# Zero matmuls in the last block of a Householder tridiagonalisation, after the product and after the row taken ahead

## The chip, the cores and the metric

One core of one Trainium2 chip runs the whole program. The metric is device time in microseconds (us) from the start to the end of one execution. The time before is a median of 3 executions.

## What is computed

The reference applies four layers to `x` (16 x 512 x 128), each with a layer norm and a relu ahead and a residual behind. Only the first layer matters here. It builds a normalised Laplacian of the 512 x 512 adjacency matrix and takes all its eigenvectors:

```python
def _L0_gnn_ref(features, A, W1, b1, W2, b2):
    deg = jnp.sum(A, axis=0) + jnp.sum(A, axis=1) - jnp.diagonal(A)
    d_inv_sqrt = jnp.where(deg > 0, jax.lax.rsqrt(deg), 0.0)
    L = jnp.diag(deg) - A
    L_norm = d_inv_sqrt[:, None] * L * d_inv_sqrt[None, :]
    _, U = jnp.linalg.eigh(L_norm)
    agg = jnp.einsum('mn,bnd->bmd', U.T, features)
    h = jax.nn.relu(agg @ W1 + b1)
    out = h @ W2 + b2
    return jnp.einsum('nm,bmd->bnd', U, out)
```

The kernel finds the eigenvectors itself. Its first part, and the only one that the change touches, reduces the symmetric matrix to tridiagonal form by 511 Householder steps (`tridiagonalise`).

## The kernel before

`tridiagonalise` holds the 512 x 512 float32 matrix as NT = 4 tiles of 128 rows (P = 128, N = 512). One Householder step m, from 1 to 511, takes the next column x of the remaining matrix, forms its norm and the shift, multiplies the matrix by x, and makes the next column from the result. The steps depend on each other, so the time of a step is the length of the chain from one `x_ready` to the next. Block b = m//P says how many tiles are left. Blocks 0 to 2 are called wide. In block 3 (m >= TAIL = 384, the last block, 128 steps) only one tile is left, and the code takes other branches. Updates of the matrix are deferred to panels of 8 steps: `pending(m)` is the range of vector pairs not yet applied, and their effect on the product is corrected by dots with x.

Each engine has its own instruction list, in the order of the code, and waits on semaphores. There is no scheduler. What a step of the last block does, by engine:

- TensorE (PE): the norm and alpha by a matmul with x as the stationary operand (L262, waits for `x_ready`); the pair dots (L264, waits for `w_ready` of the step before); the product A x of one tile (L228); in steps with m%8 == 0 a transpose of the panel's pairs (L211); in steps with m%8 == 2 (and in step 387) the deferred update of a tile in PSUM (L217); the two dots of the reflector (L270, waits for `y_ready`); and the row taken ahead for the next step (L274, waits for `bu_ready` and `p_col_ready`). Each of these float32 matmuls is recorded as two passes, each with a weight load.
- VectorE (DVE): the close of the step before (L350 kappa, L359 w, L362 its row), the corrections by rows (L405), the reciprocal of the norm (L384, waits for the square root), then a chain of small operations on 128 x 1 operands up to y (L415, which gives `y_ready`), the scaled x and y (L446 to L449), and the next x (L487, which gives `x_ready`).
- ScalarE (ACT): the square root of the norm (L305, waits for L262), the copy of an updated tile (L296, waits for L217), and the column p (L316, waits for y, gives `p_col_ready`), in this order.

`streamed(m, count)` issues matmuls of a zero operand (128 x 128 by 128 x 512, bfloat16, tile `zero_stream`). They add zero to a PSUM bank whose content is not changed by it. In the wide blocks they stand in three places of a step, with counts from `streams(m)`. In the last block `streams` gives (0,0,0). Two helper lines matter besides:

```python
def ax_wide(m): return psum[5][:,0:P] if m<TAIL else psum[0][:,2:3]
...
ins=nc.tensor.matmul(ax_wide(m),a[:,t,TAIL:N],XG[:,t,X_:X_+1].broadcast_to([P,P if m<TAIL else 1]),...)
```

The first says where the product goes: one column of PSUM bank 0 in the last block. The second is L228: the moving operand is x, repeated 128 times in the wide blocks and once in the last.

Of the kernel before, what the change touches and what calls it, by code (L numbers as in the profile page):

```python
# [8 lines left out]
P=128  # L9
N=512  # L10
NT=N//P
# [114 lines left out]
def panel_block(p): return PANEL*p//P  # L126
def panel_lag(p): return (5,4,4,3)[panel_block(p)]
def update_from(p): return (1,1,2,2)[panel_block(p)]
# [8 lines left out]
def pending(m):  # L137

    s=[slot(q) for q in range(max(1,PANEL*version(m)),m)]
    return (min(s),max(s)+1) if s else None  # L140
def copies_of(v):

    return sum(NT-panel_block(p) for p in range(v))
def update_tile(m):

    p=m//PANEL-1
    if p<0: return None
    t=panel_block(p)+m%PANEL-update_from(p)
    return (p,t) if m%PANEL>=update_from(p) and t<NT else None
def ends_panel(m): return m>=PANEL and m%PANEL==0  # L150
# [9 lines left out]
def streams(m):  # L160

    b=m//P; kind=2 if ends_panel(m) else 3 if m>PANEL and m%PANEL==1 else 1 if update_tile(m) else 0
    if b==NT-1: return (0,0,0)
    return (1 if b<2 else 0,((3,2,9,6),(3,2,3,4),(3,2,2,5))[b][kind],2)
def still_tile(m):

    p=m//PANEL-1
    if p<0: return (NT-1,0)
    b=panel_block(p)
    if b and b==m//P: return (b-1,copies_of(p))  # L170
    return (NT-1,copies_of(p)) if b+m%PANEL-update_from(p)<NT-1 else (b,copies_of(p)+1)

def tridiagonalise(nc, sem, psum, ident, ones, below, sub, A0, A1_, V, tau, esub):

    with ExitStack() as c:
        sb1=lambda n,s: c.enter_context(nc.sbuf_tensor(n,s,F32))
        SPREAD=32; E_,X_,Y_,C_,PC_,G_=range(6); CW=G_+2*SPREAD; SLOTS=2*PANEL
        XG=sb1("vectors",[P,NT,CW]); prod=sb1("pair_products",[P,NT,2,SLOTS]); gp=sb1("norm_and_pair_parts",[P,1+2*SLOTS]); cprod=sb1("correction_products",[P,2,NT,2*SLOTS]); cor=sb1("correction",[P,2,NT])
        sq=sb1("small_products",[P,3,NT]); dp=sb1("dot_parts",[P,2]); px=sb1("A_x_col",[P,NT]); xm=sb1("x_below",[P,NT]); ym=sb1("y_below",[P,NT]); xq=sb1("x_by_shift",[P,NT]); xt=sb1("x_scaled",[P,NT]); yq=sb1("y_scaled",[P,NT]); ubh=sb1("half_bu",[P,NT])
        junk=sb1("products",[P,NT,N]); s=sb1("refl",[P,2,10]); tiny=sb1("tiny",[P,1]); dsub=sb1("delta_sub",[P,NT,N])  # L180
        still=c.enter_context(nc.sbuf_tensor("zero_stream",[P,N],BF16))
# [4 lines left out]
        MA=psum[0:4]; XR,GT=psum[4:6]  # L186
# [3 lines left out]
        halves=lambda a: a[:,1:1+2*SLOTS].rearrange("p (e s) -> p e s",s=SLOTS)  # L190
        def pair_dots(m): return halves(psum[6]) if m<SEP else halves(psum[0]) if m<TAIL else by_kind(psum[1])
        def dots(m): return psum[6][:,2+2*SLOTS:4+2*SLOTS] if m<TAIL else psum[0][:,0:2]
        def ax(m): return psum[5][:,0:1] if m<TAIL else psum[0][:,2:3]
        def ax_wide(m): return psum[5][:,0:P] if m<TAIL else psum[0][:,2:3]
        A=(A0,A1_)
        Y,R,H,T2,N2_,S_,T0,Q,KAP,KAPH=range(10)
        with nc.Block() as block:
            @block.tensor
            def _(pe):
                pe.wait_ge(x_ready,1)  # L200
                for t in range(NT):
                    nc.tensor.matmul(MA[t][:],ident[:],A0[:,t,:],start=True,stop=True).then_inc(master,1)
                def streamed(m, count):
                    t,copies=still_tile(m)
                    if count and copies: pe.wait_ge(A_copied,copies)
                    for _ in range(count):
                        nc.tensor.matmul(MA[t][:],still[:,0:P],still[:],start=False,stop=True,skip_group_check=True)  # L207
                def transposed(p):
                    lo=G_+PANEL*(p%2)
                    for t in range(panel_block(p),NT):  # L210
                        ins=nc.tensor.transpose(GT[0:SPREAD+PANEL,t*P:(t+1)*P],XG[:,t,lo:lo+SPREAD+PANEL],ident[:])  # L211
                    ins.then_inc(gt_ps,1)
                def updated(p, t):
                    c0=PANEL*p
                    pe.wait_ge(gt_copied,3*p+3)
                    pe.wait_ge(A_copied,copies_of(p))
                    nc.tensor.matmul(MA[t][:,c0:N],gta[:,t*P:(t+1)*P],gtb[:,c0:N],start=False,stop=True,skip_group_check=True).then_inc(up_ps,1)  # L217
                def pivot(m): return ident[:,m%P:m%P+1].broadcast_to([P,P])
                def last_slot(m): return G_+SPREAD+pending(m)[1] if pending(m) else G_
                for m in range(1,N):  # L220
                    b=m//P; a=A[version(m)%2]; L=pending(m); tiles=pe_tiles(m)
                    def product():
                        if not tiles: return
                        pe.wait_ge(A_copied,copies_of(version(m)))
                        if b<NT-1 and m>PANEL: pe.wait_ge(gt_copied,3*((m-1)//PANEL))
                        down=range(NT-1,b-1,-1) if b<2 else range(b,NT)
                        for t in down:
                            ins=nc.tensor.matmul(ax_wide(m),a[:,t,TAIL:N],XG[:,t,X_:X_+1].broadcast_to([P,P if m<TAIL else 1]),start=t==down[0],stop=t==down[-1])  # L228
                            if b==0 and t==down[1]: streamed(m,1)
                        ins.then_inc(Ax_ps,1)  # L230
                    pe.wait_ge(x_ready,m)
                    if b<NT-1:
                        for t in range(b,NT):
                            ins=nc.tensor.transpose(XR[:,t*P:(t+1)*P],XG[:,t,X_:X_+1].broadcast_to([P,P]),ident[:])  # L234
                        ins.then_inc(xrow_ps,1)
                        if m>=SEP:
                            pe.wait_ge(nrm_ready,m); pe.wait_ge(kap_ready,m-1)
                            nc.tensor.matmul(NG[:,0:1],ones[:],gp[:,0:1],start=True,stop=True).then_inc(s2_ps,1)
                        if m>1: pe.wait_ge(ub_ready,m-1); pe.wait_ge(w_ready,m-1)
                        nc.tensor.matmul(ROWS[:,X_:last_slot(m)],pivot(m),XG[:,b,X_:last_slot(m)],start=True,stop=True).then_inc(sel_ps,1)  # L240
                        streamed(m,streams(m)[0])
                        if m<SEP:
                            pe.wait_ge(nrm_ready,m)
                            if m>1: pe.wait_ge(kap_ready,m-1); pe.wait_ge(gp_ready,m-1)
                            nc.tensor.matmul(NG,ones[:],gp[:],start=True,stop=True).then_inc(s2_ps,1)  # L245
                        else:
                            pe.wait_ge(gp_ready,m-1)
                            nc.tensor.matmul(pair_dots(m),ones[:],halves(gp),start=True,stop=True).then_inc(g_ps,1)
                        product()
                        if ends_panel(m): transposed(m//PANEL-1)  # L250
                        early=streams(m)[1]-1 if m>PANEL and m%PANEL==1 else 0
                        streamed(m,early)
                        if update_tile(m): updated(*update_tile(m))
                        streamed(m,streams(m)[1]-early)
                        pe.wait_ge(dp_ready,m)
                        nc.tensor.matmul(dots(m),ones[:],dp[:],start=True,stop=True).then_inc(dot_ps,1)  # L256
                        streamed(m,streams(m)[2])
                    else:
                        xx=XG[:,NT-1,X_:X_+1].broadcast_to([P,P])
                        pe.wait_ge(e_ready,m-TAIL+1)  # L260
                        if m==TAIL: pe.wait_ge(kap_ready,m-1)
                        nc.tensor.matmul(NG[:,0:2],xx,XG[:,NT-1,E_:X_+1],start=True,stop=True).then_inc(s2_ps,1)  # L262
                        pe.wait_ge(ub_ready,m-1); pe.wait_ge(w_ready,m-1)
                        nc.tensor.matmul(pair_dots(m)[:,:,L[0]:L[1]],xx,by_kind(XG[:,NT-1,:])[:,:,L[0]:L[1]],start=True,stop=True).then_inc(g_ps,1)  # L264
                        product()
                        if ends_panel(m): transposed(m//PANEL-1)
                        if update_tile(m): updated(*update_tile(m))
                        streamed(m,streams(m)[1])
                        pe.wait_ge(y_ready,m)
                        nc.tensor.matmul(dots(m),V[:,NT-1,m-1:m].broadcast_to([P,P]),XG[:,NT-1,Y_:Y_+2],start=True,stop=True).then_inc(dot_ps,1)  # L270
                        streamed(m,streams(m)[2])
                    if TAIL<=m+1<N:
                        pe.wait_ge(ub_ready,m); pe.wait_ge(pc_ready,m)
                        nc.tensor.matmul(ROWS[:,PC_:last_slot(m+1)],pivot(m+1),XG[:,NT-1,PC_:last_slot(m+1)],start=True,stop=True).then_inc(sel_ps,1)  # L274

                p=PANELS-1
                pe.wait_ge(w_ready,LAST); pe.wait_ge(ub_ready,LAST)
                transposed(p)
                updated(p,NT-1)

                for t in range(NT):
                    pe.wait_ge(squares,t+1)
                    ins=nc.tensor.matmul(XR[:],ones[:],dsub[:,t,:],start=t==0,stop=t==NT-1)
                ins.then_inc(rest_ps,1)
# [1865 lines left out]
```

## Time and profile before

| | |
|---|---|
| median of 3 runs | 4098.8 us (4097.18 to 4100.27) |
| the profiled execution, its own time | 4102.27 us |
| its span | 4100.2 us |
| mean granted TensorE clock over the span | 0.858 |
| steps 384 to 511 (last block) | from 1707.4 to about 2100.5 us of the span |
| busy over the span | PE 3204.2 us, DVE 3297.1 us, ACT 1534.2 us |

Times in the rows are us from the start of the span. The granted clock is in shares of full speed: 1.00 is 2.4 GHz and 0.50 is 1.2 GHz. A row of the timeline that says x2 merges two instructions, and its duration runs from the start of the first to the end of the second. PEld are the weight loads, which overlap the matmuls.

### The profile page before, as it was taken

What the parts mean: (1) busy time and instruction counts of PE and PEld (TensorE: products, weight loads), DVE (VectorE), ACT (ScalarE), POOL (GpSimd) and SP (SyncE); (2) the same over time, 40 slices, a digit from 0 to 9 for tenths busy, and PEclk for the clock granted to TensorE, in tenths of its full rate; (3) what the DMA queues carried; (4) which work ended last, traced back from release to release, by engine and by line L of the source; (5) the groups of instructions that cost most, each with busy time, mean ns of one, the idle gap of its engine ahead of it and who ended that gap; (6) DMA issues with size and microseconds to landing.
All of it is one profiled execution on the core that took longest, in us unless ns stands there. A gap on an engine that the chain in (4) does not pass through costs nothing. (4 is left out here: it accounts for less than half of the span.)

```text
span 4100.2 us, 61184 instructions
## 1 busy us (share of the span) xinstructions
PE 3204.2 (78%) x13932; PEld 1946.8 (47%) x14106; DVE 3297.1 (80%) x21659; ACT 1534.2 (37%) x5534; POOL 55.7 (1%) x71
## 2 busy tenths in 40 slices
PE   5888888888889999888877566555128899998859
PEld 3555555555555555677754222343014443454337
DVE  7999999999999999999989899999964323455467
ACT  2444444333333434333323322112113325554545
POOL 0000000000000000000000000000000000120000
PEclk8999999999999999855559788655569999999969
DMA  0000000000000000000000000000020000000001
GB/s 11 1 1 1 1 1 1 1 1 2 1 1 1 1 2 2 1 1 1 1 1 1 1 1 1 1 1 1 0 71 1 0 0 0 0 1 0 0 6 37
DMA packets 14157, 16.38 MB, mean 4 GB/s; under 512 B 571, under 2 KB 10214, under 8 KB 13798
## 3 DMA queue, kind: packets, MB, share of 16 engines
q1 hardware_dynamic: 13798, 12.48, 1.1%
q8 instruction: 117, 1.92, 0.2%
q14 instruction: 242, 1.98, 0.2%
HBM read 8.28 MB, written 4.19 MB: 3 GB/s over the span
## 5 line engine op out<-in xcount | busy, mean ns | idle before, releaser
L207 PE MATMUL ps<-zero_stream 128*128 128x512 bf16 x2168 | 650.6, 380 | 6.0
L305 ACT ACTIVATE refl<-ps,tiny 128x1 f32<-128x1 f32 x511 | 133.6, 261 | 435.7 <-PE ps L245 280.5
L207 PEld LDWEIGHTS ps<-zero_stream 128*128 128x128 bf16 x2324 | 252.1, 121 | 91.4 <-issue 31.6
L256 PEld LDWEIGHTS ps<-dot_parts,ones 128*128 128x128 f32 x766 | 114.5, 188 | 333.7 <-DVE dot_parts L434 332.8
L319 ACT ACTIVATE vectors<-WihT,refl 128x4 f32<-128x4 f32 (+2 forms) x383 | 115.0, 300 | 401.0 <-DVE refl L440 396.0
L256 PE MATMUL ps<-dot_parts,ones 128*128 128x2 f32 x766 | 146.2, 261 | 143.3 <-DVE dot_parts L434 140.6
L234 PE MATMUL ps<-ident,vectors 128*128 128x128 f32 x1148 | 207.1, 289 | 18.3 <-DVE vectors L487 1.3
L381 DVE CUSTOM_DVE_ANT_0 products<-ps,UT 128x511 f32<-128x511 f32 (+60 forms) x426 | 215.0, 533 | 6.8 <-PE ps L234 6.4
L234 PEld LDWEIGHTS ps<-ident,vectors 128*128 128x128 f32 x1148 | 115.1, 135 | 206.1 <-DVE vectors L487 205.6
L687 ACT ACTIVATE sturm_signs<-sturm_products,sign_bias 128x576 bf16<-128x576 f32 x96 | 74.4, 775 | 352.4 <-DVE products_mark L714 352.4
L1727 ACT ACTIVATE gates<-ps,gate_bias 128x512 f32<-128x512 f32 (+1 forms) x252 | 152.7, 637 | 130.9 <-PE ps L1714 95.9
L381 DVE CUSTOM_DVE_ANT_0 products<-ps,U 128x499 f32<-128x499 f32 (+57 forms) x402 | 199.2, 524 | 0.6 <-issue 0.3
L228 PE MATMUL ps<-vectors,UT 128*128 128x128 f32 (+1 forms) x1096 | 194.9, 299 | 0.3
L228 PE MATMUL ps<-vectors,U 128*128 128x128 f32 (+1 forms) x1050 | 186.7, 298 | 0.3
L1040 DVE SCALAR_TENSOR_TENSOR fac_state<-leaf_pivots,neg_e_rows,ps 128x12 f32<-128x12 f32 (+5 forms) x1022 | 184.3, 222 | 0.7 <-DVE leaf_pivots L1049 0.4
L1049 DVE RECIPROCAL leaf_pivots<-fac_state 128x12 f32<-128x12 f32 (+5 forms) x1022 | 182.0, 219 | 0.0
L991 PE MATMUL ps<-WhhT,ident 128*128 128x192 f32 (+5 forms) x128 | 65.5, 615 | 133.2 <-DVE leaf_pivots L1049 116.8
L228 PEld LDWEIGHTS ps<-vectors,UT 128*128 128x128 f32 x1096 | 166.6, 211 | 2.4
L487 DVE SCALAR_TENSOR_TENSOR vectors<-x_scaled,ps,y_scaled 128x4 f32<-128x4 f32 (+3 forms) x510 | 116.2, 228 | 57.3 <-PE ps L256 3.7
L228 PEld LDWEIGHTS ps<-vectors,U 128*128 128x128 f32 x1050 | 159.4, 211 | 2.0
L240 PE MATMUL ps<-vectors,ident 128*128 128x52 f32 (+7 forms) x766 | 150.3, 281 | 2.5 <-DVE vectors L359 1.7
L773 DVE TENSOR_TENSOR sturm_products<-x_times_p,e_times_p 128x64 f32<-128x64 f32 x672 | 146.7, 218 | 0.0
(611 smaller groups left out, 8413.6 us busy)
## 6 DMA issues: line engine op xcount, KB each, us to landing
out_dram<-x SPq DMA_DIRECT2D x16, 256.0 KB, 2.3
adj<-in_adj_dram SPq DMA_DIRECT2D x1, 1024.0 KB, 5.3
l2w_in<-in_L_gnn_W_dram SPq DMA_DIRECT2D x2, 128.0 KB
Wqkv<-in_L_gnn_Wqkv_dram SPq DMA_DIRECT2D x1, 192.0 KB
L_gnn_W<-in_L_gnn_W_dram SPq DMA_DIRECT2D x2, 64.0 KB
L_gnn_Wg<-in_L_gnn_Wg_dram SPq DMA_DIRECT2D x2, 64.0 KB
x<-in_x_dram SPq DMA_DIRECT2D x4, 0.5 KB
L_gnn_Wo<-in_L_gnn_Wo_dram SPq DMA_DIRECT2D x1, 64.0 KB
```

The lines of the kernel that those rows point to most:

```text
L207: nc.tensor.matmul(MA[t][:],still[:,0:P],still[:],start=False,stop=True,skip_group_check=True)
L228: ins=nc.tensor.matmul(ax_wide(m),a[:,t,TAIL:N],XG[:,t,X_:X_+1].broadcast_to([P,P if m<TAIL else 1]),start=t==down[0],stop=t==down[-1])
L234: ins=nc.tensor.transpose(XR[:,t*P:(t+1)*P],XG[:,t,X_:X_+1].broadcast_to([P,P]),ident[:])
L240: nc.tensor.matmul(ROWS[:,X_:last_slot(m)],pivot(m),XG[:,b,X_:last_slot(m)],start=True,stop=True).then_inc(sel_ps,1)
L256: nc.tensor.matmul(dots(m),ones[:],dp[:],start=True,stop=True).then_inc(dot_ps,1)
L305: nc.scalar.activation(s[:,u,Y:Y+1],NG[:,0:1] if wide else NG[:,1:2],ACT.Sqrt,bias=tiny[:,0:1]).then_inc(root,1)
L381: mark("Ax",nc.vector.tensor_tensor_reduce(out=junk[:,t,m:hi],in0=XR[:,m:hi],in1=a[:,t,m:hi],scale=1.0,scalar=0.0,op0=ALU.mult,op1=ALU.add ...
L487: nc.vector.scalar_tensor_tensor(out=XG[:,sl,X_],in0=xt[:,sl],scalar=dots(m)[:,0:1],in1=yq[:,sl],op0=ALU.mult,op1=ALU.subtract).then_inc(x ...
L773: r.inc(nc.vector.tensor_tensor(poly[:,h%2,u+1],xp[:],ep[:,u%2],ALU.add))
L1040: r.inc(nc.vector.scalar_tensor_tensor(out=state[:,dr,0:going_on],in0=before,scalar=e2[:,i+dr:i+dr+1],in1=less(dr,0,going_on),op0=ALU.mult ...
L1049: r.inc(nc.vector.reciprocal(pivots(dr,j,u,0,going_on),state[:,dr,0:going_on]))
L1727: ins=nc.scalar.activation(gt[:,u,g,0:width(p)],bank(p,u,g),ACT.Tanh,bias=gate_bias[:,0 if g==G else 1,k:k+1],scale=1.0 if g==G else 0.5)
```

## The change

The last block gets zero matmuls: three behind the product (two in the steps with a tile update), and two at the end of the step. The call for those at the end is moved behind the row taken ahead (L274), where before it stood behind the dots (L270) with a count of zero. The zero matmuls of the last block go to PSUM bank 4, which the last block does not use otherwise, without a wait. The product writes 128 columns of bank 0 in place of one, and its moving operand is x repeated 128 times, as in the wide blocks.

```diff
 def streams(m):
     b=m//P; kind=2 if ends_panel(m) else 3 if m>PANEL and m%PANEL==1 else 1 if update_tile(m) else 0
-    if b==NT-1: return (0,0,0)
+    if b==NT-1: return (0,2 if update_tile(m) else 3,2)
     return (1 if b<2 else 0,((3,2,9,6),(3,2,3,4),(3,2,2,5))[b][kind],2)
 def still_tile(m):
     p=m//PANEL-1
+    if m//P==NT-1: return (NT,0)
     if p<0: return (NT-1,0)
...
-        def ax(m): return psum[5][:,0:1] if m<TAIL else psum[0][:,2:3]
-        def ax_wide(m): return psum[5][:,0:P] if m<TAIL else psum[0][:,2:3]
+        def ax(m): return psum[5][:,0:1] if m<TAIL else psum[0][:,P:P+1]
+        def ax_wide(m): return psum[5][:,0:P] if m<TAIL else psum[0][:,P:2*P]
...
-                        nc.tensor.matmul(MA[t][:],still[:,0:P],still[:],start=False,stop=True,skip_group_check=True)
+                        nc.tensor.matmul(psum[t][:],still[:,0:P],still[:],start=False,stop=True,skip_group_check=True)
...
-                            ins=nc.tensor.matmul(ax_wide(m),a[:,t,TAIL:N],XG[:,t,X_:X_+1].broadcast_to([P,P if m<TAIL else 1]),start=t==down[0],stop=t==down[-1])
+                            ins=nc.tensor.matmul(ax_wide(m),a[:,t,TAIL:N],XG[:,t,X_:X_+1].broadcast_to([P,P]),start=t==down[0],stop=t==down[-1])
...
                         streamed(m,streams(m)[1])
                         pe.wait_ge(y_ready,m)
                         nc.tensor.matmul(dots(m),V[:,NT-1,m-1:m].broadcast_to([P,P]),XG[:,NT-1,Y_:Y_+2],start=True,stop=True).then_inc(dot_ps,1)
-                        streamed(m,streams(m)[2])
                     if TAIL<=m+1<N:
                         pe.wait_ge(ub_ready,m); pe.wait_ge(pc_ready,m)
                         nc.tensor.matmul(ROWS[:,PC_:last_slot(m+1)],pivot(m+1),XG[:,NT-1,PC_:last_slot(m+1)],start=True,stop=True).then_inc(sel_ps,1)
+                    if m>=TAIL: streamed(m,streams(m)[2])
```

Only the list of TensorE changes in its instructions. Line numbers of the changed kernel are higher by one from `still_tile` on, except for the row taken ahead, which stays L274. The first place is TensorE's list from the dots of step 384 to the product of step 385. Before:

```order
L270 MATMUL ps<-vectors,WihT 128x2
L274 MATMUL ps<-vectors,ident 128x49
L262 MATMUL ps<-vectors 128x2
L264 MATMUL ps<-vectors 128x2x9
L228 MATMUL ps<-vectors,U 128x1
```

and of the change, up to the dots of step 385:

```order
L271 MATMUL ps<-vectors,WihT 128x2
L274 MATMUL ps<-vectors,ident 128x49
L208 MATMUL ps<-zero_stream 128x512 x2
L263 MATMUL ps<-vectors 128x2
L265 MATMUL ps<-vectors 128x2x9
L229 MATMUL ps<-vectors,U 128x128
L208 MATMUL ps<-zero_stream 128x512 x3
L271 MATMUL ps<-vectors,WihT 128x2
```

Two zero matmuls now stand between the row (L274) and the norm of the next step (L262, now L263), and three between the wider product and the dots. The second place is the step with a tile update, 386, from the norm to the row. Before:

```order
L262 MATMUL ps<-vectors 128x2
L264 MATMUL ps<-vectors 128x2x10
L228 MATMUL ps<-vectors,U 128x1
L217 MATMUL ps<-pairs_rows_neg,pairs_rows 128x136
L270 MATMUL ps<-vectors,WihT 128x2
L274 MATMUL ps<-vectors,ident 128x49
```

and of the change:

```order
L263 MATMUL ps<-vectors 128x2
L265 MATMUL ps<-vectors 128x2x10
L229 MATMUL ps<-vectors,U 128x128
L218 MATMUL ps<-pairs_rows_neg,pairs_rows 128x136
L208 MATMUL ps<-zero_stream 128x512 x2
L271 MATMUL ps<-vectors,WihT 128x2
L274 MATMUL ps<-vectors,ident 128x49
```

The update (L217, now L218) keeps its place ahead of the zero matmuls, so the copy of the tile on ScalarE does not wait for them.

## Rows read from the trace of the kernel before

**Rows 1.** The page: granted TensorE clock in tenths, in 40 equal slices.

```profile
PEclk8999999999999999855559788655569999999969
```

**Rows 2.** Windows: span, busy (instructions) by engine, clock, DMA share, GB/s; blocks 2, 3.

```profile
1675.00:1700.00 25.00, 23.03 (x133) 14.05 (x134) 22.92 (x213) 10.11 (x55) 0.00 (x0) 1.00 0.01 2
...
1725.00:1750.00 25.00, 20.96 (x85) 19.38 (x84) 22.82 (x189) 9.53 (x52) 0.00 (x0) 0.50 0.00 1
```

**Rows 3.** Timeline (start, duration, engine), one plain step at clock 0.50.

```profile
1901.71 0.23 DVE L487 SCALAR_TENSOR_TENSOR vectors<-x_scaled,ps,y_scaled 128x1 f32<-128x1 f32 x1
...
1902.02 0.56 PE L262 MATMUL ps<-vectors 128*128 128x2 f32 x2
...
1902.62 0.26 ACT L305 ACTIVATE refl<-ps,tiny 128x1 f32<-128x1 f32 x1 [0.81 <-PE ps L262]
...
1902.91 0.16 DVE L384 RECIPROCAL refl<-refl 128x1 f32<-128x1 f32 x1
...
1904.11 0.50 PEld L270 LDWEIGHTS ps<-vectors,WihT 128*128 128x128 f32 x2 [0.59 <-DVE vectors L415]
...
1904.75 0.23 DVE L487 SCALAR_TENSOR_TENSOR vectors<-x_scaled,ps,y_scaled 128x1 f32<-128x1 f32 x1
```

**Rows 4.** Timeline, the row and norm of the step whose norm ran at full clock.

```profile
1710.39 0.39 PE L274 MATMUL ps<-vectors,ident 128*128 128x49 f32 x2
...
1710.52 0.23 DVE L487 SCALAR_TENSOR_TENSOR vectors<-x_scaled,ps,y_scaled 128x1 f32<-128x1 f32 x1
...
1710.80 0.41 PE L262 MATMUL ps<-vectors 128*128 128x2 f32 x2
...
1711.25 0.26 ACT L305 ACTIVATE refl<-ps,tiny 128x1 f32<-128x1 f32 x1 [0.63 <-PE ps L262]
...
1711.54 0.16 DVE L384 RECIPROCAL refl<-refl 128x1 f32<-128x1 f32 x1
```

**Rows 5.** Timeline, DVE: the first and the last x made for the block.

```profile
1707.42 0.23 DVE L487 SCALAR_TENSOR_TENSOR vectors<-x_scaled,ps,y_scaled 128x2 f32<-128x2 f32 x1
...
2097.39 0.23 DVE L487 SCALAR_TENSOR_TENSOR vectors<-x_scaled,ps,y_scaled 128x1 f32<-128x1 f32 x1
```

**Rows 6.** Timeline, PE and PEld, full clock: pairs ahead of and behind zero matmuls.

```profile
308.20 0.38 PE L207 MATMUL ps<-zero_stream 128*128 128x512 bf16 x1
308.42 0.28 PE L256 MATMUL ps<-dot_parts,ones 128*128 128x2 f32 x2
...
559.20 0.40 PE L240 MATMUL ps<-vectors,ident 128*128 128x52 f32 x2
559.43 0.38 PE L207 MATMUL ps<-zero_stream 128*128 128x512 bf16 x1
...
1707.07 0.59 PE L207 MATMUL ps<-zero_stream 128*128 128x512 bf16 x2
...
1707.29 0.40 PEld L274 LDWEIGHTS ps<-vectors,ident 128*128 128x128 f32 x2
```

**Rows 7.** Timeline: the first and the last of the steps that carry a tile update.

```profile
1716.05 0.28 ACT L296 COPY UT<-ps 128x144 f32<-128x144 f32 x1 [1.35 <-PE ps L217]
...
1716.22 0.39 ACT L316 ACTIVATE vectors<-vectors,refl 128x1 f32<-128x1 f32 x1
...
1716.48 0.23 DVE L487 SCALAR_TENSOR_TENSOR vectors<-x_scaled,ps,y_scaled 128x1 f32<-128x1 f32 x1
...
1719.93 0.23 DVE L487 SCALAR_TENSOR_TENSOR vectors<-x_scaled,ps,y_scaled 128x1 f32<-128x1 f32 x1
...
2085.20 0.22 DVE L487 SCALAR_TENSOR_TENSOR vectors<-x_scaled,ps,y_scaled 128x1 f32<-128x1 f32 x1
...
2088.29 0.23 DVE L487 SCALAR_TENSOR_TENSOR vectors<-x_scaled,ps,y_scaled 128x1 f32<-128x1 f32 x1
```

**Rows 8.** Windows of 1 us in block 0, where the clock fell for a few us.

```profile
305.00:306.00 1.00, 1.00 (x4) 0.42 (x3) 1.00 (x7) 0.60 (x3) 0.00 (x0) 0.50 0.00 0
...
308.00:309.00 1.00, 1.00 (x6) 0.43 (x4) 0.62 (x5) 0.60 (x2) 0.00 (x0) 0.93 0.00 0
```

**Rows 9.** Timeline, PE, the sum over the squares behind the last step.

```profile
2104.79 6.46 PE L283 MATMUL ps<-delta_sub,ones 128*128 128x512 f32 x8 [1.82 <-DVE delta_sub L498]
```

## The prediction, made before the changed kernel ran

> **What bounds the kernel now.** I read the page first, for the granted clock [rows 1]: it is near 1 over the wide blocks, and falls in the slices that hold the last block. The windows say how far: 1.00 (2.4 GHz) late in block 2, 0.50 (1.2 GHz) in block 3, with DVE busy 22.8 of 25 us in both [rows 2]. So DVE is the busiest engine of the last block, and the question is which of its waits end on TensorE. For that I read one plain step in the timeline, with X as the start of L487, which makes x. The pair of the norm (L262) starts at X+0.31, the square root (L305) at X+0.91, the reciprocal (L384) at X+1.20, and the next L487 follows at X+3.04 [rows 3]. The square root starts as L262 ends (1902.58 against 1902.62), and the reciprocal starts 0.03 us after the root ends. From L384 to the next L487 there are 1.84 us of operations on DVE one behind the other; the dots L270 lie in that stretch beside the scaling of x and y. The step is therefore (X to L384, on TensorE and ScalarE) + 1.84.
>
> The first steps of the block still ran at the clock of the wide blocks. In one of them X is 1710.52, L262 starts at X+0.28 and takes 0.41 in place of 0.56, the square root starts at X+0.73 and L384 at X+1.02 [rows 4]. So a full clock with TensorE otherwise idle is worth 1.20 - 1.02 = 0.18 us a step. Over the block the mean step is (2097.39 - 1707.42)/127 = 3.07 us [rows 5], close to the plain 3.04.
>
> **The change part by part.** The five zero matmuls are there to keep TensorE busy between its short float32 pairs, which holds the clock if it does what the same five do in block 2. There they stand in steps of about 3.5 us at a clock of 1.00 [rows 2]; here five (four with an update) stand in steps of 3.0 us. I take it that the clock holds.
>
> *The two behind the row.* These are on the path. At full clock the row L274 starts at 1710.39 = X-0.13 [rows 4], set by the column p from ScalarE, which the change does not touch. Behind a pair of that form (52 columns) a zero matmul starts 0.23 later [rows 6], so the first starts at X+0.10. Each takes its place for 0.215 (a pair starts 0.22 behind a single one [rows 6]), so the second starts at X+0.31 and the norm's matmul can begin at X+0.53, in place of X+0.28. Held up so, the pair is shorter: a pair of two columns queued behind a zero matmul takes 0.28, not 0.38 to 0.41 [rows 4, 6], since its weights were loaded under the zeros (the load of L274 starts at 1707.29, and the zeros in front end at 1707.66 [rows 6]). It ends at X+0.81. From the end of the pair to L384 it is 0.33 (1711.21 to 1711.54 [rows 4]), so L384 comes at X+1.14, against 1.20 now. The gain of a plain step is 0.06 us, a third of the 0.18 that the clock is worth: the zeros behind the row give the rest back. Times 127 steps, less 0.1 for the one step that had the full clock without zeros: 7.5 us.
>
> The Trainium skill bears on this pair, "TensorE: Matmul & The Clock Gate", section "Measured speedup vs the span model": a weight load overlaps matmuls in flight only when it uses other row groups. All loads here use all rows, so by that rule the norm's load would begin only when the second zero matmul is through. The trace disagrees: the load at 1707.29 starts while the zeros are in flight [rows 6]. The third rival prices that way.
>
> *The update steps.* In 17 steps the update L217 at half clock holds up the copy L296 on ScalarE, and L316 stands behind it in ScalarE's list: the copy waited 1.35 us for L217, L316 starts at 1716.22, and the row, the norm and the whole step are late. Such a step takes 3.45 us at first (1716.48 to 1719.93) and 3.09 at the end (2085.20 to 2088.29) [rows 7], since the update narrows. Over the plain 3.04 that is 0.41 falling to 0.05, mean 0.23, times 17 = 3.9 us. At full clock the passes of L217 take half the array time, and it starts earlier, since L262 and L264 ahead of it are shorter: I put its end at about X+1.4 and the copy's (0.28) at X+1.75, before y is made at about X+2.2. The zeros stand behind L217, not ahead of it. So the 3.9 us go.
>
> *The three ahead of the dots.* L264 and the wide product come behind the norm; with 0.25 to 0.3 for each pair the product is issued by X+1.1, and three zeros take it to X+1.8 or so. The dots can start at X+2.40 now (1904.11 [rows 3]), and at X+2.34 then. Cover 0.5 us; if the clock were half, it would be gone. So 0. The same cover hides the wider product: 128 columns in place of one are 0.05 us a pass at full clock, on a wait (y) that ends 1 us later. Bank 4 and the wait on no semaphore cost nothing that a row shows; zeros at the end of the last step lie beside DVE's close.
>
> *Behind the block.* The sum over squares, 8 passes in 6.46 us at half clock [rows 9], would end up to 1.4 us sooner at full clock, held by DVE's squares. The last zeros are issued well before it, and when block 3 began the clock outlasted the last zeros by some 3.5 us and not by much more (they end at 1707.66, and the pair at 1710.80 is the last that I found at its full-clock length [rows 4, 6]). I take 0.3 of 0 to 1.4.
>
> Sum: 7.5 + 3.9 + 0.3 = 11.7 us. Against the profiled execution (span 4100.2, own time 4102.27) that gives 4090.6; the median of the runs is 3.5 lower, so 4098.8 - 11.7 = 4087.1 us.
>
> **The rivals.**
> 1. *The clock is worth all of it* (0.05). If the zeros behind the row did not delay the norm, a step gains 0.18: 127 x 0.18 + 3.9 + 0.3 = 27, so 4072 us. For it: the norm at full clock. Against it: the row starts 0.13 before X, and two zeros need 0.43, while only 0.41 is free between row and norm, 0.23 of which the row itself takes.
> 2. *Slower: the clock does not hold* (0.12). The clock fell for some 3 us even among zeros, at 305 us, and came back at 308 [rows 8]. In such a dip each pair takes 0.5 (the loads of L270 [rows 3]) and each zero 0.43, so a step holds 5 x 0.5 + 5 x 0.43 = 4.6 us of TensorE, where it has 3.0. A dip of 3 to 4 us covers most of one such step: about 1.4 us lost. Eight dips in 127 steps eat the gain; 14 make the kernel slower by 0.2%. With 20 dips it is 4098.8 - 11.7 + 28 = 4115 us. A clock that stays low would give 127 x 1.6 = 200 us more; but then TensorE never idles, and in block 0 it was in such a full stretch that the clock came back (PE 1.00 of 1.00 busy [rows 8]). Against many dips: the mix is that of block 2, at 1.00.
> 3. *The zeros hold the norm longer* (0.13). If the norm's pair took its idle 0.41 behind the zeros, it would end at X+0.94 and L384 would come at X+1.27: 0.07 later than now. 127 x 0.07 = 9 lost, 3.9 + 0.3 gained: 4103.5 us. The same comes if the row is taken 0.13 later than I read, and halfway between lies no change. Against it: the queued pair of 0.28.
>
> **How the numbers follow.** The forecast has 0.70; its own range is 4082 to 4094 (gain of a plain step between 0.03 and 0.10 us, update steps 3 to 4 us). The range of 8 in 10 is 4081 to 4102: it leaves out rival 1, most of rival 2 and the end of rival 3. A measurement of this kernel tells about 0.2%, 8.2 us, from no change. The forecast is beyond that by 3.5 us only, so of its 0.70 I give 0.58 to faster and 0.12 to same; rival 1 adds 0.05 to faster; of rival 3, 0.10 is same and 0.03 slower; rival 2 gives 0.03 to same and 0.09 to slower. That is faster 0.63, same 0.25, slower 0.12.
>
> **What the changed profile would show.** Windows over the last block at a clock of 1.00. In a plain step the zeros behind the row starting at X+0.10, the norm's matmul at X+0.53 with a duration of 0.28, the square root at X+0.85, L384 at X+1.14, the step 2.98 us. In the update steps L316 no later than in others, and a step no longer than a plain one. Between the zeros ahead of the dots and the dots an idle TensorE of some 0.5 us. The block from the first to the last L487 in 379 us, not 390. I am wrong if the norm's matmul starts later than X+0.6, if the windows show a clock under 1 with TensorE full, or if L384 moves and the next L487 does not.

## The result and the profile after

The changed kernel takes 4086.49 us (median of 12 runs, 4081.09 to 4095.34), beside 4098.59 us before (median of 12, one of which took 9530.26 us and hardly moves the median). The ratio is 0.9971, 95% interval 0.9962 to 0.9980: faster by 0.29%. The prediction was 4087.1 us, with a range of 4081 to 4102.

The page of the changed kernel, its line of the granted clock (compare [rows 1]):

```profile
PEclk8999999999999999999979788655568999999969
```

The three slices that lie wholly in the last block go from 5 to 9, and the one that holds its end from 5 to 7. Windows in the block, with the columns of [rows 2]:

```profile
1725.00:1750.00 25.00, 22.32 (x128) 14.71 (x127) 22.81 (x195) 9.81 (x53) 0.00 (x0) 1.00 0.01 2
...
1975.00:2000.00 25.00, 23.49 (x107) 16.61 (x107) 19.34 (x164) 8.20 (x45) 0.00 (x0) 0.73 0.00 1
...
2075.00:2100.00 25.00, 22.16 (x105) 15.19 (x105) 18.77 (x157) 8.60 (x46) 0.00 (x0) 0.80 0.00 1
```

The clock is 1.00 in all windows of the block but two. A plain step in the timeline, beside [rows 3] and [rows 4]; L208 are the zeros, L263 the norm, L306 the square root, L385 the reciprocal, L488 the next x:

```profile
1896.87 0.39 PE L274 MATMUL ps<-vectors,ident 128*128 128x48 f32 x2
...
1896.99 0.23 DVE L488 SCALAR_TENSOR_TENSOR vectors<-x_scaled,ps,y_scaled 128x1 f32<-128x1 f32 x1
1897.09 0.59 PE L208 MATMUL ps<-zero_stream 128*128 128x512 bf16 x2
...
1897.31 0.41 PEld L263 LDWEIGHTS ps<-vectors 128*128 128x128 f32 x2
...
1897.53 0.28 PE L263 MATMUL ps<-vectors 128*128 128x2 f32 x2
...
1897.84 0.26 ACT L306 ACTIVATE refl<-ps,tiny 128x1 f32<-128x1 f32 x1 [0.75 <-PE ps L263]
...
1898.14 0.16 DVE L385 RECIPROCAL refl<-refl 128x1 f32<-128x1 f32 x1
...
1898.33 0.81 PE L208 MATMUL ps<-zero_stream 128*128 128x512 bf16 x3
...
1899.34 0.38 PE L271 MATMUL ps<-vectors,WihT 128*128 128x2 f32 x2 [0.20 <-DVE vectors L416]
...
1899.97 0.23 DVE L488 SCALAR_TENSOR_TENSOR vectors<-x_scaled,ps,y_scaled 128x1 f32<-128x1 f32 x1
```

With X = 1896.99 the zeros start at X+0.10, the norm at X+0.54 with 0.28, the square root at X+0.85, the reciprocal at X+1.15, the step is 2.98 us. Behind it there are 1.83 us on DVE, as before. TensorE waits 0.20 us between the three zeros and the dots (L271).

One of the two stretches at a lower clock, from the update step 474 on:

```profile
1979.02 0.32 PE L218 MATMUL ps<-pairs_rows_neg,pairs_rows 128*128 128x48 f32 x2
...
1979.17 0.59 PE L208 MATMUL ps<-zero_stream 128*128 128x512 bf16 x2
...
1979.38 0.20 ACT L297 COPY U<-ps 128x48 f32<-128x48 f32 x1 [0.51 <-PE ps L218]
...
1980.02 0.38 PE L271 MATMUL ps<-vectors,WihT 128*128 128x2 f32 x2 [0.25 <-DVE vectors L416]
...
1980.65 0.23 DVE L488 SCALAR_TENSOR_TENSOR vectors<-x_scaled,ps,y_scaled 128x1 f32<-128x1 f32 x1
1980.91 1.06 PE L208 MATMUL ps<-zero_stream 128*128 128x512 bf16 x2
...
1981.76 0.42 PE L263 MATMUL ps<-vectors 128*128 128x2 f32 x2
...
1984.79 0.22 DVE L488 SCALAR_TENSOR_TENSOR vectors<-x_scaled,ps,y_scaled 128x1 f32<-128x1 f32 x1 [0.54 <-PE ps L271]
```

The two zeros of step 474 (0.59) still run at full clock; those behind its row take 1.06, so the clock fell in between. The step behind is 4.14 us long, and now the dots (L271) are late too. Three such steps and a part of a fourth cost 4.1 us, the second stretch (from step 506) 3.0 us. The block as a whole, from the first to the last x as in [rows 5]:

```profile
1708.87 0.23 DVE L488 SCALAR_TENSOR_TENSOR vectors<-x_scaled,ps,y_scaled 128x2 f32<-128x2 f32 x1
...
2095.11 0.22 DVE L488 SCALAR_TENSOR_TENSOR vectors<-x_scaled,ps,y_scaled 128x1 f32<-128x1 f32 x1
```

That is 386.2 us against 390.0. In this execution the block therefore gained 3.7 us, of 11.0 that it gains at an even clock (an experiment below shows this). The profiled execution was also the longest of the twelve (4095.34 us).

### The profile page after: what moved, and what is told of

Same layout as the page of the kernel before. It is cut to its first block and busy times, and to the rows that moved or that the text cites. A ratio compares the mean times of both kernels' runs of the same rounds, so it can differ in the third digit from the quotient of the medians.

```text
span 4093.2 us, 62604 instructions
## 1 busy us (share of the span) xinstructions
PE 3235.9 (79%) x14729; PEld 1875.9 (46%) x14729; DVE 3286.4 (80%) x21659; ACT 1537.5 (38%) x5534; POOL 55.7 (1%) x71
## 5 line engine op out<-in xcount | busy, mean ns | idle before, releaser
L208 PE MATMUL ps<-zero_stream 128*128 128x512 bf16 x2947 | 877.1, 383 | 0.0
L208 PEld LDWEIGHTS ps<-zero_stream 128*128 128x128 bf16 x2947 | 318.3, 121 | 107.8 <-issue 33.8
L306 ACT ACTIVATE refl<-ps,tiny 128x1 f32<-128x1 f32 x511 | 133.6, 261 | 434.6 <-PE ps L246 280.5
L229 PE MATMUL ps<-vectors,UT 128*128 128x128 f32 x1096 | 188.7, 294 | 0.0
L229 PE MATMUL ps<-vectors,U 128*128 128x128 f32 x1050 | 182.1, 296 | 0.0
L488 DVE SCALAR_TENSOR_TENSOR vectors<-x_scaled,ps,y_scaled 128x4 f32<-128x4 f32 (+3 forms) x510 | 116.2, 228 | 60.3 <-PE ps L257 4.7
L640 PE MATMUL ps<-sturm_signs,ident_flags 128*128 128x512 bf16 x96 | 40.5, 422 | 142.7 <-ACT sturm_signs L688 142.7
L229 PEld LDWEIGHTS ps<-vectors,UT 128*128 128x128 f32 x1096 | 151.1, 194 | 2.4
```

Of the source, the lines that this page charges most:

```text
L208: nc.tensor.matmul(psum[t][:],still[:,0:P],still[:],start=False,stop=True,skip_group_check=True)
L306: nc.scalar.activation(s[:,u,Y:Y+1],NG[:,0:1] if wide else NG[:,1:2],ACT.Sqrt,bias=tiny[:,0:1]).then_inc(root,1)
L488: nc.vector.scalar_tensor_tensor(out=XG[:,sl,X_],in0=xt[:,sl],scalar=dots(m)[:,0:1],in1=yq[:,sl],op0=ALU.mult,op1=ALU.subtract).then_inc(x ...
```

## The experiments

The experiments were timed in three batches (the changed kernel's first row is from a batch of its own), each beside runs of the kernel before on the same chip, so each ratio belongs to its own batch. "Block" is the time from the first to the last x of the last block in the profiled execution. "Falls" are the steps in which the clock fell to 0.50 and later came back; 474, 498 and 506 are update steps, and 467, 499 and 507 stand right behind one.

| kernel | ratio to before (95%) | block, us | plain step, us | clock in the block |
|---|---|---|---|---|
| changed kernel | 0.9971 (0.9962 to 0.9980) | 386.2 | 2.98 | 1.00, falls at 474, 506 |
| the same again | 0.9972 (0.9962 to 0.9982) | 390.3 | 2.98 | 1.00, falls at 474, 498, 506 |
| five ahead of the dots, none behind the row | 0.9947 (0.9934 to 0.9961) | 367.4 | 2.83 | 1.00, fall at 499 |
| three behind the row | 1.0044 (1.0029 to 1.0060) | 405.3 | 3.19 | 1.00, no fall |
| none ahead of the dots | 1.0219 (1.0203 to 1.0234) | 474.8 | 3.74 | 0.50 |
| one each side of the row | 0.9938 (0.9925 to 0.9952) | 362.5 | 2.83 | 1.00, no fall |
| three ahead of the dots only | 1.0160 (1.0145 to 1.0176) | 457.8 | 3.59 | 0.50 |
| narrow product | 1.0274 (1.0258 to 1.0290) | 501.4 | 3.94 | 0.50 |
| one each side, copies later | 0.9934 (0.9920 to 0.9947) | 364.2 | 2.83 | 1.00, falls at 467, 499, 507 |
| three ahead in update steps too | 0.9975 (0.9965 to 0.9986) | 379.0 | 2.98 | 1.00, no fall |
| narrow product, four ahead | 0.9972 (0.9962 to 0.9981) | 379.0 | 2.98 | 1.00, no fall |
| all the good parts | 0.9925 (0.9912 to 0.9939) | 360.5 | 2.83 | 1.00, no fall |

**Where the zeros stand.** The first theory is that of the prediction: the zeros behind the row hold the norm and give back two thirds of what the clock is worth. All five ahead of the dots:

```diff
-    if b==NT-1: return (0,2 if update_tile(m) else 3,2)
+    if b==NT-1: return (0,4 if update_tile(m) else 5,0)
```

> The zeros behind the row are moved ahead of the dots: five there (four in update steps), none behind the row. Theory A (the zero matmuls behind the row give back two thirds of what the clock is worth, since they hold the norm's matmul from X+0.28 to X+0.53): the norm starts at X+0.28, the reciprocal comes at X+1.02 in place of X+1.14, a plain step takes 2.86 us in place of 2.98, and the last block 363 us, if the clock holds; the kernel about 4072 us. Rival B (the place of the zeros does not matter, the reciprocal is bound by DVE's own chain at about X+1.1): a step of 2.95 to 2.98, time as the changed kernel, 4086 us. Rival C (the idle stretch of TensorE is now longer in one piece and the clock falls): windows near 0.50 for much of the block, steps over 3.0, 4100 us or more.

It took 4072.88 us beside 4091.72. The timeline of a plain step of this kernel:

```profile
1901.73 0.22 DVE L488 SCALAR_TENSOR_TENSOR vectors<-x_scaled,ps,y_scaled 128x1 f32<-128x1 f32 x1
...
1902.01 0.38 PE L263 MATMUL ps<-vectors 128*128 128x2 f32 x2
...
1902.43 0.26 ACT L306 ACTIVATE refl<-ps,tiny 128x1 f32<-128x1 f32 x1 [0.60 <-PE ps L263]
...
1902.72 0.16 DVE L385 RECIPROCAL refl<-refl 128x1 f32<-128x1 f32 x1
...
1904.56 0.22 DVE L488 SCALAR_TENSOR_TENSOR vectors<-x_scaled,ps,y_scaled 128x1 f32<-128x1 f32 x1
```

The norm starts at X+0.28 and the reciprocal comes at X+0.99, so the step is 2.83 us. Theory A holds, the place does matter (rival B falls), and the clock held but for one fall, so rival C falls as well. The reciprocal came 0.03 earlier than the X+1.02 of [rows 4]: that step's norm, at 0.41, was already part slowed, where a full-clock one takes 0.38.

One zero more behind the row:

```diff
-    if b==NT-1: return (0,2 if update_tile(m) else 3,2)
+    if b==NT-1: return (0,2 if update_tile(m) else 3,3)
```

> One more zero matmul behind the row, three there and three ahead of the dots. Theory A: each zero there is on the path at full clock with 0.215 us, the norm starts at X+0.74, the reciprocal comes at X+1.35, a plain step takes 3.19 us, the block 27 us more than with two: about 4113 us. Rival B (the place does not matter): no change, 4086 us.

It took 4110.59 us beside 4091.72, a step of 3.19. In its timeline the norm waits for the third zero:

```profile
1902.22 0.22 DVE L488 SCALAR_TENSOR_TENSOR vectors<-x_scaled,ps,y_scaled 128x1 f32<-128x1 f32 x1
1902.31 0.83 PE L208 MATMUL ps<-zero_stream 128*128 128x512 bf16 x3
1902.97 0.28 PE L263 MATMUL ps<-vectors 128*128 128x2 f32 x2
1903.58 0.16 DVE L385 RECIPROCAL refl<-refl 128x1 f32<-128x1 f32 x1 [0.35 <-ACT refl L306]
```

The norm starts at X+0.75 and the reciprocal at X+1.36: 0.215 us a step for one zero, as theory A says. Also, one zero split off to stand between the dots and the row:

```diff
-    if b==NT-1: return (0,2 if update_tile(m) else 3,2)
+    if b==NT-1: return (0,2 if update_tile(m) else 3,1)
...
                         nc.tensor.matmul(dots(m),V[:,NT-1,m-1:m].broadcast_to([P,P]),XG[:,NT-1,Y_:Y_+2],start=True,stop=True).then_inc(dot_ps,1)
+                        streamed(m,1)
```

> One of the two zeros behind the row is moved between the dots and the row, one stays behind the row, three stay ahead of the dots. Theory A: between the dots and the row TensorE waits 0.2 to 0.3 us for the column p from ScalarE, so the zero there is nearly hidden; the one behind the row ends at X+0.31 to X+0.35, the norm starts there, the reciprocal comes at X+1.04 to X+1.08, a plain step takes 2.88 to 2.92 us: the kernel 4074 to 4080 us, with the clock as in the changed kernel. Rival B (the place does not matter): 4086 us.

It took 4064.36 us beside 4091.72, with steps of 2.83 us, better than expected. A plain step of the last kernel of the table, which has the same places:

```profile
1900.21 0.39 PE L275 MATMUL ps<-vectors,ident 128*128 128x41 f32 x2
...
1900.34 0.22 DVE L488 SCALAR_TENSOR_TENSOR vectors<-x_scaled,ps,y_scaled 128x1 f32<-128x1 f32 x1
1900.43 0.39 PE L208 MATMUL ps<-zero_stream 128*128 128x512 bf16 x1
1900.65 0.35 PE L263 MATMUL ps<-vectors 128*128 128x2 f32 x2
...
1901.33 0.16 DVE L385 RECIPROCAL refl<-refl 128x1 f32<-128x1 f32 x1
```

The norm starts 0.03 later than it could (X+0.31), but its pair is 0.03 shorter (0.35), so the single zero costs nothing. It fits because the row is taken 0.13 before X and the norm 0.28 behind it.

**What holds the clock.** Zeros left out at one place or the other:

```diff
-    if b==NT-1: return (0,2 if update_tile(m) else 3,2)
+    if b==NT-1: return (0,0,2)
```

> The three zeros ahead of the dots are left out, the two behind the row stay. If the three are needed for the clock: windows of the block well under 1.00, and at 0.50 the two zeros behind the row hold the norm by 0.85 us in place of 0.43, so that a step takes 3.4 to 3.6 us: the kernel about 4150 us. If two zeros a step hold the clock too: a step of 2.98 as now and 4086 us.

```diff
-    if b==NT-1: return (0,2 if update_tile(m) else 3,2)
+    if b==NT-1: return (0,2 if update_tile(m) else 3,0)
```

> Three zeros ahead of the dots (two in update steps) and none behind the row. If three a step hold the clock: the norm at X+0.28, the reciprocal at X+0.99, a plain step of 2.83 us, the block 363 us. If they don't: clock 0.50 and every pair at its long duration, the three zeros 1.28 us, in all 3.4 us of TensorE work in a step: a step of 3.2 to 3.5 us, the block 410 to 440 us.

They took 4180.40 us (beside 4091.72) and 4165.58 us (beside 4097.97). Neither two nor three zeros a step hold the clock, and both kernels are far slower than the one without any, since each zero then takes 0.43 us. Steps of 3.74 and 3.59 were above my ranges. In a step of the first (X = 1906.96) the row, itself slower, lets the zeros start only at X+0.30, so the norm starts at X+1.15 and the reciprocal comes at X+1.90. In a step of the second (X = 1906.84) the reciprocal comes at X+1.20, as before the change, but the next x waits 0.66 us for the dots, which stand behind the three slow zeros. Then the product was put back to one column, with the five zeros left in place:

```diff
-        def ax_wide(m): return psum[5][:,0:P] if m<TAIL else psum[0][:,P:2*P]
+        def ax_wide(m): return psum[5][:,0:P] if m<TAIL else psum[0][:,P:P+1]
...
-                            ins=nc.tensor.matmul(ax_wide(m),a[:,t,TAIL:N],XG[:,t,X_:X_+1].broadcast_to([P,P]),start=t==down[0],stop=t==down[-1])
+                            ins=nc.tensor.matmul(ax_wide(m),a[:,t,TAIL:N],XG[:,t,X_:X_+1].broadcast_to([P,P if m<TAIL else 1]),start=t==down[0],stop=t==down[-1])
```

> The product of the last block goes back to one column; the zeros stay as in the changed kernel. Theory A (the 128 columns are off the path, since y waits for DVE and the product ends over 0.5 us before): a plain step of 2.98 us, no difference of time in steps at full clock. Rival D (the wider product is needed to hold the clock): windows under 1.00 for much of the block, steps over 4 us there, 4100 us or more.

It took 4210.22 us beside 4097.97: rival D, against me. The window over most of its block:

```profile
1720.00:2080.00 360.00, 360.00 (x1381) 270.37 (x1380) 248.79 (x2079) 107.77 (x586) 0.00 (x0) 0.50 0.00 1
```

TensorE is busy in 360 of 360 us and the clock is 0.50 throughout. Its timeline shows the slow zeros in front of the norm:

```profile
1902.34 0.23 DVE L488 SCALAR_TENSOR_TENSOR vectors<-x_scaled,ps,y_scaled 128x1 f32<-128x1 f32 x1 [0.47 <-PE ps L271]
1902.38 0.36 PEld L208 LDWEIGHTS ps<-zero_stream 128*128 128x128 bf16 x2
1902.59 1.05 PE L208 MATMUL ps<-zero_stream 128*128 128x512 bf16 x2
...
1903.44 0.42 PE L263 MATMUL ps<-vectors 128*128 128x2 f32 x2
...
1904.20 0.16 DVE L385 RECIPROCAL refl<-refl 128x1 f32<-128x1 f32 x1 [0.81 <-ACT refl L306]
```

The norm at X+1.10 and the reciprocal at X+1.86, against X+1.20 without any zeros [rows 3]; besides, x itself waits for the dots (0.47 us in the first row). This is the slower rival of the prediction come true, by an edit that I had put at nothing. Was it the product's columns as such, or the work that they give? The narrow product with one zero more in each step (two more in update steps) tells:

```diff
-    if b==NT-1: return (0,2 if update_tile(m) else 3,2)
+    if b==NT-1: return (0,4,2)
```

> The product at one column, as in the kernel whose clock fell for the whole block, but four zeros ahead of the dots in every step (there three, and two in update steps), two behind the row. If the wide product held the clock only by the work that it gives TensorE: the clock is 1.00 over the block, a plain step 2.98 us and the block 378 to 380 us. If float32 columns or their place count for something of their own: clock 0.50 and steps of about 4.3 us, the block over 500 us.

It took 4082.82 us beside 4094.31, with no fall and a block of 379.0 us. So it was not the columns of the product as such: one zero more ahead of the dots (two more in the update steps) stands in for them.

**Why the clock fell now and then.** The changed kernel was run again, and then with three zeros in the update steps as well:

> The changed kernel once more, beside the others on this chip. By the account of the time so far a plain step takes 2.98 us and the time is 0.2 to 0.35% under the kernel before, less where the clock falls for a dozen us once or twice in the block: each such fall costs about 4 us. If the falls of the first profile were tied to its steps 474 and 506, they come at the same steps again; if not, elsewhere or nowhere.

```diff
-    if b==NT-1: return (0,2 if update_tile(m) else 3,2)
+    if b==NT-1: return (0,3,2)
```

> The changed kernel with three zeros ahead of the dots in the update steps too, not two. All clock falls seen so far in the block begin in an update step (474, 498, 506: the ones with one zero less and a narrow update). Theory E (the missing zero is what lets the clock fall): no fall in the block, every window at 1.00, the block 378 us, plain and update steps 2.98 us, and the time about 8 us under the changed kernel's, at 4079 us beside 4098 of before. Rival F (the falls come from something else that meets update steps, the update or the copy): falls in the same steps, the block 384 to 390 us, time as the changed kernel.

In the second profiled execution the clock fell in steps 474 and 506 as in the first, and in 498 too. With three zeros everywhere no window of the block was under 1.00. Windows and the ends of the block for that kernel:

```profile
1720.00:2060.00 340.00, 303.74 (x1719) 204.91 (x1752) 308.65 (x2623) 138.14 (x741) 0.00 (x0) 1.00 0.01 1
```

```profile
1702.41 0.23 DVE L488 SCALAR_TENSOR_TENSOR vectors<-x_scaled,ps,y_scaled 128x2 f32<-128x2 f32 x1
...
2081.44 0.23 DVE L488 SCALAR_TENSOR_TENSOR vectors<-x_scaled,ps,y_scaled 128x1 f32<-128x1 f32 x1
```

The block takes 379.0 us, where the prediction had 379. In the changed kernel the falls hang on the zero that the update steps lack, as far as two profiled executions that lack it (five falls) and one that has it (none) tell; the best version below (no fall) against the same without that zero (three falls) says the same. The missing zero is not enough for a fall, though: the kernels with three behind the row and with one zero on each side of the row lack it too, and the clock fell in neither, one profiled execution each. With five ahead of the dots, and in the kernel with the copies later, the clock fell not in the update step but in the first 1.1 us of the step behind it. All falls come late in the block, where the update is narrow (48 columns in step 474, 136 in step 386); whether its width has to do with it was not tried.

The 8 us that I expected of the added zero did not come in the timed runs: 0.9975 against 0.9971 and 0.9972, with intervals that overlap. Both profiled executions of the changed kernel were the longest of their kernel (4095.34 and 4093.96 us, medians 4086.49 and 4086.80), so the falls may be rarer in the other runs. That was not shown, and the profiled execution of the narrow product with four ahead was its kernel's longest too (4088.56, median 4082.82), without a fall.

**The best version.** In the step behind a panel's end ScalarE makes three copies ahead of the square root, which then starts at X+0.87. They were moved behind it:

```diff
-                    if new_rows and SEP<=m<TAIL+PANEL: rows_copied(m//PANEL-1)
+                    if new_rows and SEP<=m: rows_copied(m//PANEL-1)
...
-                    if m>TAIL and m%PANEL==0: rows_copied(m//PANEL-1)
```

> As the kernel with one zero between dots and row and one behind the row, and in the last block the three copies of the transposed pairs on ScalarE stand behind the square root of the next step, not ahead of it. In the steps behind a panel end the square root now starts at X+0.87, when the copies are through, against X+0.70 elsewhere. If the copies are what holds it: X+0.70 there too, 15 steps each 0.17 us shorter, 2.5 us in all. If the row or the norm holds it: no change.

With one zero on each side of the row, the square root now starts at X+0.70 in those steps too, and the steps behind a panel's end went from 3.00 to 2.83 us; all steps are 2.83 but for three falls (467, 499, 507) and five others (384, 416, 422, 472, 478). It took 4071.53 us beside 4097.97: the 2.5 us are in the profile, but the ratios (0.9934 and 0.9938) don't show them. With three zeros in the update steps as well:

> The best parts together: one zero between the dots and the row, one behind the row, three ahead of the dots in every step, and the ScalarE copies of the pairs behind the square root. Theory A and E: no fall of the clock, every step 2.83 us, the block 360 us, the time 30 us under before: ratio 0.9926. If the falls stay: block 364 us, ratio 0.9934.

It took 4063.58 us beside 4094.31, ratio 0.9925, no fall, and a block of 360.5 us: 31 us under the kernel before, where the change as made gives 12. That beats the changed kernel, whose interval lies apart. Against the kernel with one zero on each side alone (0.9938, 0.9925 to 0.9952) the times don't decide.

## Why the prediction was right

**The path of a step.** The prediction's step was (X to the reciprocal) + 1.84 us, and only the first part was to move. The second part is 1.83 to 1.84 in the changed kernel and in every variant whose clock holds. Right.

**Two zeros behind the row give back most of it.** Predicted at X+0.10, X+0.53, X+0.81 (the norm's end), X+1.14; read at 0.10, 0.54, 0.82, 1.15 in the step above, median 1.14. One zero more costs 0.215, and none gives X+0.99. What the full clock is worth was put at 0.18 and is 0.21; the term of the sum was read from other rows, so it came out right at 0.055. The zeros then give back 0.15 of 0.21, seven tenths and not two thirds. Rival 3, a pair of its idle length behind the zeros and a reciprocal at X+1.27, did not come.

**The update steps.** Put at 3.9 us. In the changed kernel an update step at full clock takes 2.98, as a plain one, and its tile copy starts at 1979.38 in the step shown above, 0.64 us ahead of the dots that wait for y. In step 386, where the update is widest, L317 waits for y (L416) and not for the copy:

```profile
1716.72 0.28 ACT L297 COPY UT<-ps 128x144 f32<-128x144 f32 x1 [0.58 <-PE ps L218]
1717.27 0.39 ACT L317 ACTIVATE vectors<-vectors,refl 128x1 f32<-128x1 f32 x1 [0.27 <-DVE vectors L416]
```

Right, with 0.27 us to spare.

**The three zeros ahead of the dots.** No cost at full clock: the dots start at X+2.35, forecast X+2.34. But the cover was put at 0.5 us and is 0.20: the zeros start at X+1.34 and end at X+2.15, where the prediction had them done by X+1.8. That the smaller cover was still enough is in part luck. Even five fit with a delay of the dots of 0.2 us that DVE's own work covers.

**Behind the block.** Put at 0.3, for the sum over squares alone. From the last x to the first product of squares it is 5.44 us against 5.93, and the sum over squares ends 0.37 sooner, counted from there: 0.9 in all. The larger part, 0.49, comes ahead of the squares, where the prediction counted nothing.

**The clock.** The step "I take it that the clock holds" was right by less than I thought. The wider product was put at nothing, "on a wait (y) that ends 1 us later". It costs nothing on the path, but these zeros do not hold the clock without it: with a product of one column the kernel is 2.7% slower than before. One of the signs of being wrong did show: two windows of the profiled execution are under 1.00 (0.73 and 0.80), TensorE never idles in the falls there, and the block took 386.2 us, not 379. The comparison with block 2 compared the zeros and forgot that the product there is wide as well. And rival 2 had the length of a fall wrong. It took 3 to 4 us and 1.4 us lost; falls of that length came in this block only in the kernel with the copies later, and cost about 1.15 us each. In the changed kernel a fall lasts 10 to 14 us and costs 3.0 to 4.1 us. The point from which rival 2 decides is then three or four falls and not eight. Its argument that a TensorE that never idles brings the clock back does not hold either: with the narrow product it never idled in 360 us, at 0.50 throughout.

**The sum.** 11.7 us predicted, 12.1 between the medians. By the profiles an even clock gives 11.0 in the block (390.0 - 379.0) and 0.9 behind it. The falls of the profiled execution take 7.2 of that. The twelve runs of the changed kernel spread over 14 us, and the stretch ahead of the block alone differs by some 8 us between the profiled executions (the first x of the block between 1700.6 and 1708.9 us), so the closeness of 4087.1 to 4086.5 is in part luck.

## What to carry to other kernels

Filler matmuls buy TensorE's clock for short matmuls that a dependent chain waits for, but only where they fill a gap: find for each place how long TensorE idles between what releases it and the next instruction on the path, and put no more there than fits (0.41 us between the row and the norm took one zero of 0.215 behind the row, not two). Too few are worse than none, since at half clock each filler takes twice as long in front of the path. When such a kernel is edited, look at the granted clock again, also for an edit off the path: here a product made narrower lost it for the whole block, and a filler left out in one step of eight went with the short falls.

## What the runs showed of the hardware

- The clock stayed at 0.50 through 360 us in which the profile shows TensorE busy for 360 (narrow product), and for 359.7 with three zeros ahead of the dots only. It stayed at 1.00 with TensorE busy for 303.7 of 340 us (five zeros in every step, wide product), and with six zeros and a narrow product, both from a start at 1.00.
- A fall of the clock in the changed kernel lasted 10 to 14 us with TensorE full. In the kernel with one zero on each side of the row and the copies later it lasted 3.4 us, with TensorE full as well. In two profiled executions of the changed kernel the clock fell in steps 474 and 506 both times, and in 498 in one of them.
- A float32 pair queued behind two 512-column matmuls is 0.10 us shorter from its first start to its last end (0.28 against 0.38); behind a single one it took 0.35. Its weights load while the matmul ahead runs (the load at 1897.31, the zeros in front until 1897.68); that this is the whole reason was not tried.
- On that load the Trainium skill, "TensorE: Matmul & The Clock Gate", section "The mechanism" (the prediction names the heading behind it), says that loads overlap matmuls in flight only when the row groups differ. The same section says that a load to the background weight buffer is also pulled ahead. Here load and matmul both use all rows and do overlap, against the first statement; whether the second is the reason no run here shows.
